# A GRU over 32 steps with a ternary projection: all steps in four rounds of TensorE's loop, and the second piece of x loaded behind the first

### Which function is being tuned?

```python
def cell(h, x):
    gi = x @ W_ih + b_ih
    gh = h @ W_hh + b_hh
    i_r, i_z, i_n = jnp.split(gi, 3, axis=-1)
    h_r, h_z, h_n = jnp.split(gh, 3, axis=-1)
    r = jax.nn.sigmoid(i_r + h_r)
    z = jax.nn.sigmoid(i_z + h_z)
    n = jnp.tanh(i_n + r * h_n)
    h_new = (1.0 - z) * n + z * h
    return (h_new, h_new)
...
scale = jnp.mean(jnp.abs(weight))
w_t = jnp.clip(jnp.round(weight / (scale + EPS)), -1.0, 1.0)
w_ste = weight + (w_t * scale - weight)
return x + jnp.einsum('bsi,oi->bso', states, w_ste) + bias
```

### What does the change do?

TensorE's program has no written-out steps any more: all 32 are four rounds of its loop of eight. For that, the initial state is transposed into the last place of the ring `hT` and the places of group 1 are set to zero, so that steps 2 and 3 of the first round also run a projection, whose result is not used. Steps 30 and 31 compute input products of steps 32 and 33 from x of the first group, loaded once more; they are not used either. The group before the last is now projected in steps 30 and 31, onto a bank that holds x and the bias, and ScalarE copies it out and stores it; before, it was projected in steps 28 and 29. The early projection of the last group stands behind the loop and goes to the bank of `ps_in`. The sum of the absolute weights goes there too. The filler product between the halves of the first input product is gone, and of two fillers ahead of it one is left. The load of x of steps 2 and 3 stands second in SyncE's queue instead of fifth, on the same semaphore as the first.

```diff
 BANK = 512
-FLAG_STEP = 2
 W_READY = 9, 11
 SIDES = 3
 PREPARE = 2
-PEELED = GROUP
-ROUNDS = (T - PEELED) // RING
+ROUNDS = T // RING
+SUM_AT = GATES * BW
 BIASES = 2 * GATES * BW
-WARM = 2
+WARM = 1
...
         states = sb("states", [P, BW, 2])
-        hT_init = sb("hT_init", [P, HALVES, B])
         hT = sb("hT", [P, HALVES, RING, B])
...
         ps_r, ps_z, ps_n = ([g[:, k, :] for g in ps_sums] for k in range(GATES))
-        ps_in = pb("ps_in")[:, 0:GATES * BW]
+        ps_free = pb("ps_in")
+        ps_in, ps_sum, ps_early = ps_free[:, 0:GATES * BW], ps_free[:, SUM_AT:SUM_AT + 1], ps_free[:, 0:D]
         ps_y = pb("ps_y")[:, 0:D]
...
         s_bias = sem("s_bias")
-        s_xb = sem("s_xb")
         s_turned = sem("s_turned")
         s_obias = sem("s_obias")
...
         s_last_y = sem("s_last_y")
         s_res_bias = sem("s_res_bias")
+        s_copied = sem("s_copied")
         s_stored = sem("s_stored")
...
-            def load_first_x(part, signal):
+            def load_first_x(part):
                 steps = slice(part * GROUP // 2, (part + 1) * GROUP // 2)
                 sp.dma_start(x_in[:, steps, :, :].rearrange("p t c b -> p (t c b)"),
-                             xT[:, part * GROUP // 2 * BW:(part + 1) * GROUP // 2 * BW]).then_inc(signal, 16)
-            load_first_x(0, s_x[0])
+                             xT[:, part * GROUP // 2 * BW:(part + 1) * GROUP // 2 * BW]).then_inc(s_x[0], 16)
+            load_first_x(0)
+            load_first_x(1)
             sp.dma_start(wi[:, 0].rearrange("p j n -> p (j n)"), w_ih[:, 0, :]).then_inc(s_wi[0], 16)
             sp.dma_start(wh[:, 0].rearrange("p j n -> p (j n)"), w_hh[:, 0, :]).then_inc(s_wh[0], 16)
             sp.dma_start(wh_z[:, 0].rearrange("p j n -> p (j n)"), w_hz[:, 0, :]).then_inc(s_wz[0], 16)
-            load_first_x(1, s_xb)
             sp.dma_start(wt[:, :, :], w_out).then_inc(s_wo, 16)
...
                 period(g, g % 2, last=True)
+                if g == LAST - 1:
+                    sp.wait_ge(s_gi, (g + 1) * GROUP)
+                    load_x(0, 0)
             sp.wait_ge(s_y, LAST)
-            store(LAST - 1, (LAST - 1) % 2)
+            sp.dma_start(y_rows[LAST * P:T * B - B, :], y[0:P - B, LAST % 2, :]).then_inc(s_stored, 16)
             sp.wait_ge(s_y, LAST + 1)
-            sp.dma_start(y_rows[LAST * P:T * B - B, :], y[0:P - B, LAST % 2, :]).then_inc(s_stored, 16)
-            sp.wait_ge(s_y, LAST + 2)
             sp.dma_start(packed(y_rows[T * B - B:, :]), last_y[:, :]).then_inc(s_stored, 16)
...
-            act.activation(table[:, :], zeros[:, 0:1], ACT.Sigmoid)
+            act.activation(table[:, :], zeros[:, 0:1], ACT.Sigmoid).then_inc(s_yseed, 1)
             def seed(s):
                 act.activation(ps_sums[s % 2], inputs[:, s % 2, 1:, :, 1], ACT.Copy).then_inc(s_seed, 1)
-            def seed_y():
-                act.activation(ps_y, out_bias[:, :], ACT.Copy).then_inc(s_yseed, 1)
+            def seed_y(rows=None):
+                act.activation(ps_y, out_bias[:, :] if rows is None else rows, ACT.Copy).then_inc(s_yseed, 1)
...
                     act.activation(w_abs[:, :, :], wt[:, :, :], ACT.Abs, accum_out=abs_sum[:, :]).then_inc(s_abs, 1)
-                if peeled(t, FLAG_STEP + 1):
+                if peeled(t, GROUP + 1):
                     act.wait_ge(s_obias, 16)
-                    act.wait_ge(s_flags, 7)
+                    act.wait_ge(s_yp, 1)
                     seed_y()
-                elif peeled(t, T - 2):
-                    act.wait_ge(s_y, LAST)
-                    seed_y()
-                elif s % GROUP == 1 and not known_below(t, 2 * GROUP) and not peeled(t, T - 3):
+                elif s % GROUP == 1 and not known_below(t, GROUP):
                     act.wait_ge(s_y, 2 * rounds + s // GROUP - 1)
-                    seed_y()
+                    if peeled(t, T - GROUP + 1):
+                        act.wait_ge(s_res_bias, 1)
+                        seed_y(x_res[:, (LAST - 1) % 2, :])
+                    else:
+                        seed_y()
...
                 step(t, t % RING, t // RING)
+            act.wait_ge(s_yp, GROUPS)
+            act.activation(y[:, (LAST - 1) % 2, :], ps_y, ACT.Copy).then_inc(s_copied, 1)
+            act.wait_ge(s_copied, 1)
+            act.dma_start(y_rows[(LAST - 1) * P:LAST * P, :], y[:, (LAST - 1) % 2, :]).then_inc(s_stored, 16)
...
             def input_product(t, s, rounds):
-                if peeled(t, GROUP // 2):
-                    pe.wait_ge(s_xb, 16)
-                elif s % GROUP == 0:
-                    pe.wait_ge(s_x[s // GROUP % 2], 16 * (rounds + 1))
+                if s == 0 or peeled(t, 1):
+                    pe.wait_ge(s_x[0], 16 * (rounds + 1 if known_below(t, 2) else rounds + 2))
+                elif s == GROUP // 2:
+                    pe.wait_ge(s_x[0], 32)
+                elif s == GROUP:
+                    pe.wait_ge(s_x[1], 16 * (rounds + 1))
                 if not known_below(t, 2):
                     pe.wait_ge(s_inputs, t)
+                if s == GROUP - 1:
+                    pe.wait_ge(s_abs, 1)
+                    pe.matmul(ps_sum, ones[:, :], abs_sum[:, :], start=True, stop=True).then_inc(s_sum, 1)
+                if s == GROUP:
+                    pe.wait_ge(s_wt, SIDES)
                 for c in range(HALVES):
                     if known_below(t, 1):
-                        if c == HALVES - 1:
-                            keep_warm(P)
                         pe.wait_ge(s_wi[c], 16)
                     done = tiles(input_bank(t), x_in[:, s % RING, c, :], wi[:, c], 0, GATES * BW,
                                  start=c == 0, stop=c == 1, seeded=False)
                 done.then_inc(s_gi, 1)
             def hidden_product(t, s):
-                old = hT_init[:, :, :] if known_below(t, 1) else hT[:, :, (s - 1) % RING, :]
+                old = hT[:, :, (s - 1) % RING, :]
+                if s == 0:
+                    for c in range(HALVES):
+                        pe.wait_ge(s_wh[c], 16)
                 for c in range(HALVES):
                     pe.wait_ge(s_hT, HALVES * t + c + 1)
-                    if known_below(t, 1):
-                        pe.wait_ge(s_wh[c], 16)
                     if c == 0:
...
                 for c in range(HALVES):
-                    if known_below(t, 1):
+                    if s == 0:
                         pe.wait_ge(s_wz[c], 16)
                     done = tiles(ps_z[s % 2], old[:, c], wh_z[:, c], 0, BW)
                 done.then_inc(s_zp, 1)
-            def project(slot, c, start=False):
+            def project(slot, c):
                 return pe.matmul(ps_y, hT[:, c, slot * GROUP:(slot + 1) * GROUP, :].rearrange("p t b -> p (t b)"),
-                                 wt[:, c, :], start=start, stop=True, skip_group_check=True)
+                                 wt[:, c, :], start=False, stop=True, skip_group_check=True)
             def project_early(slot, c):
                 for q in range(GROUP - 1):
-                    done = pe.matmul(ps_y[q * B:(q + 1) * B, :], hT[:, c, slot * GROUP + q, :], wt[:, c, :],
-                                     start=False, stop=True, tile_position=(0, q * B), skip_group_check=True)
+                    done = pe.matmul(ps_early[q * B:(q + 1) * B, :], hT[:, c, slot * GROUP + q, :], wt[:, c, :],
+                                     start=c == 0, stop=c == 1, tile_position=(0, q * B), skip_group_check=True)
                 return done
...
-            def step(t, s, rounds, first=None):
+            def step(t, s, rounds):
                 hidden_product(t, s)
-                if not peeled(t, T - 2, T - 1):
-                    input_product(t + 2, (s + 2) % RING, rounds + (s + 2) // RING)
-                if peeled(t, 1):
-                    pe.wait_ge(s_inputs, 2)
-                    pe.wait_ge(s_abs, 1)
-                    pe.matmul(ps_y[:, 0:1], ones[:, :], abs_sum[:, :], start=True, stop=True).then_inc(s_sum, 1)
-                if peeled(t, FLAG_STEP):
-                    pe.wait_ge(s_wt, SIDES)
-                    set_flags(ps_y)
-                if peeled(t, T - 1):
-                    pe.wait_ge(s_yseed, GROUPS - 1)
-                    for c in range(HALVES):
-                        done = project_early(LAST % 2, c)
-                    done.then_inc(s_yp, 1)
-                elif peeled(t, T - GROUP, T - GROUP + 1):
-                    c = t - (T - GROUP)
-                    if c == 0:
-                        pe.wait_ge(s_y, LAST - 1)
-                    done = project((LAST - 1) % 2, c, start=c == 0)
-                    if c == HALVES - 1:
-                        done.then_inc(s_yp, 1)
-                elif s % GROUP >= GROUP - HALVES and not known_below(t, GROUP) and not peeled(t, T - 2):
+                input_product(t + 2, (s + 2) % RING, rounds + (s + 2) // RING)
+                if s % GROUP >= GROUP - HALVES:
                     c = s % GROUP - (GROUP - HALVES)
```

(41 more changed lines are left out.)

### What did one profiled run look like?

One profiled execution on the slowest core, in us unless ns is written; L12 is line 12 of the kernel. 1 busy time (PEld: TensorE's weight loads), 2 busy tenths in 40 slices (PEclk: granted clock), 3 DMA queues, 4 the chain that ended last, 5 costly groups with the idle time before them and its releaser, 6 DMA issues.

```text
span 81.1 us, 5182 instructions
## 1 busy us (share of the span) xinstructions
PE 66.4 (82%) x2126; PEld 45.9 (57%) x2126; DVE 62.2 (77%) x321; ACT 37.6 (46%) x171; POOL 0.2 (0%) x4
## 2 busy tenths in 40 slices
PE   4999878967589877997699779977997789997640
PEld 4955556655356656665466556655665566665510
DVE  2083579999879886898789988898889777979760
ACT  0420574464435444444644465556555554454600
POOL 0000000000000000000000000000000000000000
PEclk9999999999999999999999999999999999999999
DMA  0999402200140012201030104010401200012202
GB/s 16 243 344 370 153 0 62 75 4 0 44 128 6 24 51 72 67 0 65 17 117 0 65 0 129 0 65 0 129 1 56 63 11 0 26 47 73 65 3 62
DMA packets 5415, 5.37 MB, mean 66 GB/s; under 512 B 1212, under 2 KB 4764, under 8 KB 5404
## 3 DMA queue, kind: packets, MB, share of 16 engines
q1 hardware_dynamic: 4684, 4.39, 17.3%
q10 hardware_dynamic: 720, 0.83, 3.3%
HBM read 4.17 MB, written 1.05 MB: 64 GB/s over the span
## 4 chain that ended last, share of the span: by engine, by line
PE 50%; DVE 37%; ACT 5%; issue 4%; ACTq 0%
PE ps_gates L296 24%; DVE n_pre L450 12%; PE ps_in L296 10%; DVE states L464 9%; PE ps_y L337 9%; DVE addends L457 7%; ACT inputs L251 5%; DVE hT L467 4%; PE ps_gates L350 4%; PE ps_y L391 3%; DVE inputs L426 2%; DVE w_above L480 1%; DVE wt L491 1%; DVE w_delta L487 0%; DVE w_ternary L483 0%
## 5 line engine op out<-in xcount | busy, mean ns | idle before, releaser
L296 PE MATMUL ps_gates<-wh,hT 128*32 128x64 f32 x992 | 21.7, 224 | 10.0 <-DVE hT L467 9.2
L296 PEld LDWEIGHTS ps_gates<-wh,hT 128*32 128x32 f32 x992 | 16.4, 109 | 21.0 <-DVE hT L467 18.2
L296 PE MATMUL ps_in<-wi,x_in 128*32 128x192 f32 x496 | 26.6, 330 | 0.0
L450 DVE TENSOR_TENSOR_SCAN n_pre<-ps_gates,inputs 128x64 f32<-128x64 f32 x64 | 15.1, 277 | 10.5 <-ACT inputs L251 8.1
L251 ACT ACTIVATE inputs<-ps_gates 128x64 f32<-128x64 f32 x32 | 7.4, 232 | 24.7 <-PE ps_gates L296 24.7
L296 PEld LDWEIGHTS ps_in<-wi,x_in 128*32 128x32 f32 x496 | 14.1, 110 | 2.5 <-issue 0.7
L464 DVE TENSOR_TENSOR_SCAN states<-factors,addends 128x64 f32<-128x64 f32 x64 | 15.2, 279 | 0.0
L256 ACT ACTIVATE addends<-n_pre 128x32 f32<-128x32 f32 x64 | 13.2, 233 | 0.2 <-DVE n_pre L450 0.2
L296 PE MATMUL ps_gates<-wh_z,hT 128*32 128x64 f32 x496 | 12.9, 219 | 0.0
L244 ACT ACTIVATE ps_gates<-inputs 128x192 f32<-128x192 f32 x32 | 10.8, 338 | 3.6 <-DVE inputs L426 3.6
L426 DVE TENSOR_TENSOR inputs<-ps_in,gate_bias 128x192 f32<-128x192 f32 x31 | 10.5, 340 | 1.4 <-PE ps_in L296 1.4
(11 more groups left out here) (45 smaller groups left out, 23.3 us busy)
## 6 DMA issues: line engine op xcount, KB each, us to landing
x_res<-x_rows SPq DMA_DIRECT2D x8, 128.0 KB, 2.2
x_in<-xT SPq DMA_DIRECT2D x7, 128.0 KB, 2.5
y_rows<-y SPq DMA_DIRECT2D x7, 128.0 KB
wi<-w_ih SPq DMA_DIRECT2D x1, 384.0 KB, 3.4
wi<-w_ih ACTq DMA_DIRECT2D x1, 384.0 KB, 5.2
wh<-w_hh SPq DMA_DIRECT2D x1, 256.0 KB, 5.4
wh<-w_hh ACTq DMA_DIRECT2D x1, 256.0 KB, 5.7
wt<-w_out SPq DMA_DIRECT2D x1, 256.0 KB, 6.1
```

The source lines that it names most:

```text
L296: done = pe.matmul(bank[j * B:(j + 1) * B, :], stationary, w[:, j, c0:c1], start=start, stop=stop, tile_position=(0, j * B), skip_group_ch ...
L450: dve.tensor_tensor_scan(n_pre[:, half, :].rearrange("p e k -> p (e k)"), ps_gates[s % 2][:, GATES - 1, c * BW:(c + 1) * BW], inputs[:, s ...
```

### How fast was the old version?

| | before |
|---|---|
| time, median of 3 runs (lowest, highest) | 83.17 us (82.11, 83.95) |
| profiled execution: time, span | 83.05 us, 81.1 us |
| TensorE matmul busy | 66.4 us, 82% of the span |
| VectorE busy | 62.2 us, 77% |
| ScalarE busy | 37.6 us, 46% |
| granted TensorE clock | 1.000 |
| chain that ended last | TensorE 50%, VectorE 37%, ScalarE 5%, issue 4% |
| instructions fetched by DMA, queue q8 | 8 packets, 0.13 MB |

### What did the forecast say?

The prediction took the kernel as bound by the recurrence, about 2.1 us a step, with TensorE filling half of the steps. Its sum: 0.2 - 0.6 + 1.0 = 0.6 us on 83.17, about 83.7 us, range 82.5 to 84.8.

### Faster or slower?

The kernel now needs 2.9% more time.

The changed kernel took 85.0 us (median of 4 runs, 84.88 to 85.25); the kernel before, beside it, 83.56 us (4 runs, 82.11 to 84.07). The ratio is 1.029 with a 95% interval of 1.017 to 1.041. So it is slower, and whether by more than 2% is not settled. The ratio compares only those executions of each kernel that lie within 1.5% of its fastest; the times of the kernel before lie in two clusters, near 81.6 and near 84 us, and why is part of what follows.

The account below looks back on a forecast made before the run.

Parts of the forecast that it names:

- 1.0 us more: At the end, step 31 gains an input product and a projection; the last product starts near 78.75 instead of 77.77 us.
- I count 0.6 us off: In the middle, code of steps 8 and later is met a second time: 0.6 us less; step 6's wait stays.
- 0.2 us later: At the start, 64 KB of x ahead of the weights delays the first input product's second half and first hidden product 0.2 us.
- The named way to the other side: Step 6's wait goes too with less code fetched, and the start costs nothing: about 82.7 us, slightly faster.

### Why was the prediction wrong?

The main cause of the outcome is the end. The sigmoid of r, one in each step, marks the steps in the timeline. In the changed kernel the input product of step 33 and the second half of the projection of the group before the last stand in step 31 (77.19 to 78.58 us) ahead of the early projection, which is that of three quarters of the last group, and of the last product. From the last sigmoid of r to the end of the span it took 6.1 us instead of 4.9, in every profile with the new end (four: 6.0 to 6.1) and in none without it (seven: 4.9). With the old end put back alone the kernel took 84.1 us instead of 85.0, still 1.1 us above the kernel before beside it (82.98); with the old end and the old load order, 82.83, beside 82.61. The load order alone put back gave 84.62.

The prediction was 83.7 us, 82.5 to 84.8, against 85.0. It put 0.6 us on top of 83.17; the kernel before, run beside the changed one, took 83.56, so 0.4 of the 1.3 us that it was short is the base, and the change was 1.4 us instead of 0.6. Step by step:

- "1.0 us more" for the end: right in mechanism, and short by 0.2. The two products took 1.4 us and the last addition moved by 0.95; what was left out is that the store of the early rows, those of the early projection, is now issued so late that the last store stands behind it in SyncE's queue, 0.23 us more (0.51 us from the addition to the issue, 0.28 before).
- "I count 0.6 us off" in the middle: this step failed, in size and in sign. The prediction took the waits of one profile as a property of the place in the program: a wait in step 6 that stays, waits in step 10 and later that go with the second meeting of the code; and it took steps 0 to 5 as free of waits. From step 7 to step 31, 0.36 us went (51.42 to 51.06), but two other profiles of the unchanged kernel took 51.07 and 51.10 there, so little or nothing of that belongs to the change. Of the lengthened steps that it counted, one was steady and did go: from step 13 to step 14 it took 2.27 us in the first profile of before, 2.26 to 2.27 in the others, and 2.10 in the changed kernel, which has about the same more in steps 18 and 26 (2.18 and 2.19 instead of 2.10). Step 10 varied without any change (2.39, 2.25, 2.38 and 2.11). And steps 0 to 7 took 1.20 us more, with waits for code in steps 2 and 4 that the first profile did not have. The change is not needed for them: the unchanged kernel had them in its second profile (0.56, 0.33 and 0.59 us in steps 2, 4 and 6; 16.95 us for steps 0 to 7) and had no wait at all in its third and fourth (14.8 us).
- "0.2 us later" for the start: the net moved by -0.06 us, within what this start does from run to run (8.79 to 9.29 us in four profiles of the unchanged kernel). But it hides two parts. With the load order put back alone the first sigmoid of r came at 8.36 us instead of 9.13, and at 8.41 in another kernel with that order, beside 8.94 to 9.22 in three that load x second (two more, at 9.43 and 9.96 us, had products at the start that took longer than usual), so the moved 64 KB cost 0.5 to 0.9 us, not the 0.2 that its bytes at the early slices' rate gave; the first half of the input weights behind it landed after 5.1 us instead of 3.3. The other part gave about the same back. The prediction had the dropped filler products at nothing, as only occupying TensorE ahead of the weights of the second half. In the first profile of the kernel before these weights were there at about 6.84 us and the product began at 7.13, behind a filler from 6.55 to 7.20; in the other three it began 0.1, 0.3 and 1.0 us after they landed. The changed kernel with the old order starts 0.4 to 0.9 us ahead of the kernel before, which has the fillers. No run puts back the fillers alone, so their share is read from the traces.
- The named way to the other side, that with less code the wait in step 6 goes as well: it did not happen. Code fetched fell from 8 packets to 5, and in all profiles of kernels whose loop begins with step 0 the wait in step 6 was there (0.52 to 0.93 us).

The sum of the parts, from the first profiles: -0.06 + 1.20 - 0.36 + 1.22 = 2.00 us of span. Between the medians it is 1.4 us (85.0 against 83.56), as the four runs of before have executions with waits for code and executions without.

What stays open: whether the changed kernel has these waits more often than the kernel before, and so whether some of the 1.20 us in steps 0 to 7 is the change's. The four timed runs of it lie within 0.4 us (84.88 to 85.25), as if all had them, while 11 of 26 runs of before lie at 81.1 to 82.1 us. With the load order put back as well, one run in four reached 81.8 us. Two kernels whose loop begins with step 0 and which load x second waited in step 2, and two with the old order did not, which would fit a fetch that stands behind the longer load phase; but the unchanged kernel, with the old order, waited there once in four profiles, and with the first eight steps written out the first code came as late as 11.0 to 11.25 us without a wait in step 2. The loop from step 0 is not ruled out as a part of it: three kernels that load x second and have their first steps written out waited in neither step 2 nor step 4, and the wait in step 6 was in all four profiles with the loop from step 0 and in two of four of the kernel before. The counts are too small to settle it. Open, too, is what else stands between the kernel with the end and the load order put back and the one before: 0.2 us by the medians, with a ratio of 1.016 (1.0065 to 1.025).

The Trainium skill, "Runtime: NRT & Kernel Launch", section "Instruction fetch mechanics", says that an engine's code is refilled in blocks of 16 KiB by a queue of the sequencer's own. The profile agrees: each q8 packet is 0.02 MB, 8 of them 0.13 MB, and the waits stand some two steps apart. The Trainium skill calls the cost of crossing a block mostly hidden in the same section; here it was 0.17 to 0.9 us of idle TensorE at a crossing in one execution and nothing in another, and the measurement decides. The Trainium skill also says there that a taken branch to code out of reach stops the engine. The loop's later rounds show nothing of that (steps 15 to 16 and 23 to 24 took 2.15 us in the changed kernel), but with the first eight steps written out ahead of the loop, TensorE stood 1.14 us at the first jump back. The kernel before, with four steps ahead of its loop, has nothing of it (2.15 us from step 11 to step 12).

### What carries over to other kernels?

Rolling the last steps into a loop puts their unneeded work on the critical path exactly where there is no next step to hide it: count it against the slack of the very last step, down to the issue queue of the last store. A wait for code in one profile can be a draw from a spread instead of a cost of its place, as three of them were here; profile the unchanged kernel two or three times before a term of the sum is built on it. At the start, the place of a load in its queue matters by which weights it delays: here 64 KB moved ahead cost 0.5 to 0.9 us. A filler product is free only if it ends before the data it waits with: here one of 0.65 us ended 0.4 us after the weights were there.

### What did the runs show that was not expected?

The same program of TensorE waits for its code in one execution (0.56, 0.33 and 0.59 us) and in the next not at all; that is 1.7 us in the time (83.67 against 81.98), more than the 1.4 us between the medians of the two kernels.

Where steps are written out mattered more than how many. With the first eight written out ahead of the loop the kernel took 87.33 us, with the last eight as well 87.39, and steps 7 to 31 up to 54.69 us instead of 51.1. With as many written out at the end instead, and the old end, it took 84.1 us, and with four at either end 85.03. Beyond the 1.14 us at the first jump back, why the first eight cost so much is open.

After an idle stretch at the start TensorE's clock fell to half in one kernel. In that with the old end and the first eight steps written out, TensorE stood from about 4.8 to 6.85 us, and then (stretch, us, PE busy with count, granted clock, DMA share, GB/s):

```profile
7.00:8.00 1.00, 1.00 (x28) 0.94 1.08 393
8.00:9.00 1.00, 0.99 (x23) 0.50 1.00 360
9.00:10.00 1.00, 1.00 (x49) 0.50 0.19 64
10.00:11.00 1.00, 1.00 (x26) 0.50 0.06 16
11.00:12.00 1.00, 1.00 (x48) 0.86 0.00 0
```

That is the lower of the two levels, 1.2 of 2.4 GHz, from 8 to about 11 us; its first sigmoids of r are 2.50 us apart instead of 2.10. The changed kernel idles almost as long there (1.89 us against 2.07), that with the old end alone 1.99 us, and in their profiles the clock stayed at 1.00; so what decides it is open. In the kernel with only the first eight steps written out the first products took 1.50 us instead of 0.86 while its granted clock read 1.00; what made them so long is open.
